# Four transposes of a routed block placed together, two of them into the banks of the product with v

### What is the reference?

```python
x = L0_attn_x                                  # 4 x 2048 x 512, f32
x = x + attention(layernorm(x))                # 16 heads of 32
n = layernorm(x)
gate = softmax(n @ Wg)                         # 8 experts
top_w, top_idx = top_2(gate), normalised
x = x + sum over the two chosen experts of top_w * (n @ We[expert])
```

### Which lines change?

TensorE transposes all four chunks of the routed block one after the other, right behind the second half of the scores. Chunks 0 and 1 go to the two banks of `pv`, chunks 2 and 3 to the two of `gp`; in the last two routed blocks the banks stay as they were. The outputs 4 and 5 are then projected in one go, followed by `logits` of chunks 0 and 1 and by the first product with v. The waits follow the new banks: the transposes wait for the last reads of `pv` and `gp`, and the first product with v waits until chunks 0 and 1 have been copied. ScalarE evacuates output 5 ahead of its copies of chunks 2 and 3 and not behind them. Iterations 1 to 14 run the new order; the last has an order of its own, which stays.

```diff
--- before.py
+++ after.py
@@ -292,6 +292,13 @@
             return pr[:, 0, 0:P], pr[:, 1, 0:RK]
         return flat[:, 0:P], flat[:, BANK:BANK + RK]
 
+
+    pv_banks = [pv[:, OCT // 2 * i:OCT // 2 * (i + 1)].rearrange("p t c w -> p (t c w)") for i in range(2)]
+
+    def t2_bank(r, c):
+        if isinstance(r, int) and r >= NB - 2:
+            return gp[:, 0 if r == NB - 1 else c % 2, :]
+        return pv_banks[c] if c < 2 else gp[:, c % 2, :]
 
     id_in = sem("id_in")
     w_in = [sem(f"w_in{w}") for w in range(3)]
@@ -579,8 +586,7 @@
             act.wait_ge(t2_ready, r * C + c + 1)
             if not (known(r) and r == 0 and c < 2):
                 act.wait_ge(lg_ready, r * C + c - 1)
-            bank = 0 if known(r) and r == NB - 1 else c % 2
-            nc.scalar.copy(xT2[:, c % 2].rearrange("p t r -> p (t r)"), gp[:, bank, :]).then_inc(xT2_done, 1)
+            nc.scalar.copy(xT2[:, c % 2].rearrange("p t r -> p (t r)"), t2_bank(r, c)).then_inc(xT2_done, 1)
 
         def gate_exponentials(r):
             act.wait_ge(gt, r * G_STEPS + 3)
@@ -615,11 +621,11 @@
             if projects:
                 evacuate(p, 4)
             exponentials(b, 1)
+            if projects:
+                evacuate(p, 5)
             if routes:
                 keep_chunk(r, 2)
                 keep_chunk(r, 3)
-            if projects:
-                evacuate(p, 5)
             upper_a(b, 0)
             if projects:
                 evacuate(p, 6)
@@ -1210,6 +1216,8 @@
             pe.wait_ge(diag_pool, b * NU + u + 1)
             if not (known(b) and b == 0 and u == 0):
                 pe.wait_ge(a_lo, b * NU + u)
+            if u == 0 and not (known(b) and (b == 0 or b == NB - 1)):
+                pe.wait_ge(xT2_done, (b - 1) * C + 2)
             for t in range(OCT):
                 for a in range(NA):
                     mm = pe.matmul(pv[a * D:(a + 1) * D, t, :, :], v4[:, a, t, :], diag[:, t * NA + a, :, :],
@@ -1238,6 +1246,10 @@
                 pe.wait_ge(xT2_done, r * C + c)
             elif last:
                 pe.wait_ge(added, NB * TPB)
+            elif not (known(r) and r == NB - 2):
+                if c == 0:
+                    pe.wait_ge(a_lo, (r + 1) * NU)
+                    pe.wait_ge(xT_lo, (r + 2) * C + C)
             elif c >= 2:
                 pe.wait_ge(xT2_done, r * C + c - 1)
             else:
@@ -1246,7 +1258,7 @@
                 if c == 0:
                     pe.wait_ge(ln2, r * LN_STEPS + LN_STEPS - TPB + t + 1)
                 mm = pe.transpose(
-                    gp[:, 0 if last else c % 2, t * P:(t + 1) * P], xn2[:, t, c * P:(c + 1) * P], ident[:, :])
+                    t2_bank(r, c)[:, t * P:(t + 1) * P], xn2[:, t, c * P:(c + 1) * P], ident[:, :])
             mm.then_inc(t2_ready, 1)
 
         def logits(b, r, c):
@@ -1310,17 +1322,13 @@
             if attends:
                 scores(b, 1, 0, OCT)
             if routes:
-                transpose2(r, 0)
-                transpose2(r, 1)
+                for c in range(C):
+                    transpose2(r, c)
             if projects:
-                project(p, 4, 5)
+                project(p, 4, 6)
             if routes:
                 logits(b, r, 0)
                 logits(b, r, 1)
-                transpose2(r, 2)
-                transpose2(r, 3)
-            if projects:
-                project(p, 5, 6)
             if attends:
                 times_v(b, 0)
             if routes:
```

### Where does the old version spend its time?

One profiled execution on the slowest core, in us unless ns is written; L12 is line 12 of the kernel. 1 busy time (PEld: TensorE's weight loads), 2 busy tenths in 40 slices (PEclk: granted clock), 3 DMA queues, 4 the chain that ended last, 5 costly groups with the idle time before them and its releaser, 6 DMA issues.

```text
span 1426.0 us, 31227 instructions
## 1 busy us (share of the span) xinstructions
PE 1371.1 (96%) x10480; PEld 1121.2 (79%) x10481; DVE 887.4 (62%) x2214; ACT 555.7 (39%) x967; POOL 475.2 (33%) x338
## 2 busy tenths in 40 slices
PE   6999999999999999999999999756999999999997
PEld 5888888888888888888888888645778888888886
DVE  5558666576586765856757657587655555555553
ACT  4446355364464553644545536343211111111111
POOL 2012232223322322233222232341365454544444
PEclk9999999999999999999999999977999999999999
DMA  6865767768678667576676675767799797888986
GB/s 230 220 164 169 234 195 211 211 189 266 202 209 254 187 208 207 173 239 201 189 227 163 222 206 145 241 223 187 149 242 204 154 175 157 172 168 158 172 167 98
DMA packets 207876, 277.57 MB, mean 195 GB/s; under 512 B 16272, under 2 KB 114960, under 8 KB 204944
## 3 DMA queue, kind: packets, MB, share of 16 engines
q1 hardware_dynamic: 177952, 206.52, 50.8%
q0 software_dynamic: 29808, 69.49, 22.7%
HBM read 133.01 MB, written 142.93 MB: 194 GB/s over the span
## 4 chain that ended last, share of the span: by engine, by line
PE 90%; issue 3%; DVE 3%; POOL 2%; DMA 1%; ACT 1%; POOLq 0%; SPq 0%; ACTq 0%
PE p_pr L1181 36%; PE p_ex_fo L1558 25%; PE p_gp L1230 11%; PE p_sc L1197 4%; PE p_ex_tp L1541 4%; PE p_pv L1215 4%; PE p_gp L1163 3%; PE p_gp L1248 2%; POOL xs_scratch L716 1%; PE p_sc L1266 1%; DVE s_w_lo L1008 1%; DMA s_ex_x<-xs_scratch 0%; DMA s_xin<-x 0%; DVE s_ex_xT L1495 0%; DMA xs_scratch<-s_xn,s_slot 0%
## 5 line engine op out<-in xcount | busy, mean ns | idle before, releaser
L1181 PE MATMUL p_pr<-s_xT,s_w_split 128*128 128x512 f32 x2304 | 548.2, 394 | 0.9 <-ACT s_outs L542 0.9
L1181 PEld LDWEIGHTS p_pr<-s_xT,s_w_split 128*128 128x128 f32 x2304 | 427.4, 188 | 94.7 <-issue 6.1
L1558 PE MATMUL p_ex_fo<-s_w_hi,s_ex_xT 128*128 x1080 | 372.2, 406 | 5.5 <-DVE s_ex_xT L1495 5.1
L1449 POOL DMA_INDIRECT out<-s_ex_y,s_row_of x135 | 208.4, 1543 | 241.8 <-issue 109.5
L1558 PEld LDWEIGHTS p_ex_fo<-s_w_hi,s_ex_xT 128*128 128x128 f32 x1080 | 204.6, 189 | 46.9 <-issue 6.5
L698 POOL TENSOR_TENSOR s_wts<-s_wts,s_total 128x1024 f32<-128x1024 f32 x32 | 75.6, 2363 | 426.9 <-DVE s_total L795 426.9
L1471 ACT CAST s_ex_xT<-p_ex_tp 128x512 fp32r<-128x512 f32 x135 | 79.1, 587 | 345.3 <-PE p_ex_tp L1541 345.3
L1558 PE MATMUL p_ex_fo<-s_w_lo,s_ex_xT 128*128 x540 | 212.4, 393 | 0.0
L716 POOL DMA_INDIRECT xs_scratch<-s_xn,s_slot x128 | 130.6, 1020 | 192.6 <-DVE s_slot L927 151.5
L1509 DVE TENSOR_SCALAR s_ex_y<-p_ex_fo,s_weight 128x512 f32<-128x512 f32 x135 | 101.3, 751 | 149.0 <-PE p_ex_fo L1558 136.1
L1230 PE MATMUL p_gp<-s_wo,s_a_split 128*128 128x512 f32 x768 | 183.5, 395 | 6.5 <-DVE s_x L826 5.7
(11 more groups left out here) (154 smaller groups left out, 1404.0 us busy)
## 6 DMA issues: line engine op xcount, KB each, us to landing
s_ex_x<-xs_scratch SPq DMA_DIRECT2D x135, 260.0 KB, 3.2
s_xin<-x SPq DMA_DIRECT2D x16, 1024.0 KB, 6.5
q_scratch<-s_outs SPq DMA_DIRECT2D x64, 256.0 KB, 6.1
s_q<-q_scratch SPq DMA_DIRECT2D x64, 256.0 KB, 4.4
k_scratch<-s_outs SPq DMA_DIRECT2D x64, 256.0 KB, 4.4
s_kdi<-k_scratch SPq DMA_DIRECT2D x64, 256.0 KB
v_scratch<-s_outs SPq DMA_DIRECT2D x64, 256.0 KB, 3.1
s_v<-v_scratch SPq DMA_DIRECT2D x64, 256.0 KB, 4.7
```

The costliest lines, as they stand in the source:

```text
L1181: mm = pe.matmul(pr[:, o % 2, :], w_split[:, sp_, w, c, f:f + P], xT[:, mp, c, :], start=(n == 0), stop=(n == 3 * C - 1))
L1449: pool.indirect_dma_start(out, bass.IndirectOffsetOnAxis(row_of[:, r:r + 1].bitcast(U32), 0), yout[:, r % Y_RING, :], None, compute_op=ALU ...
L1558: mm = pe.matmul(fo[:, r % PR_RING, :], xT[:, r % PR_RING, s_, c, :], w.rearrange("p e m -> p (e m)"), start=(k == 0), stop=(k == 3 * C - 1))
```

### What were the times without the change?

| what | value |
|---|---|
| time, median of 3 runs | 1429.84 us (1428.96 to 1432.69) |
| profiled execution, its own time | 1427.78 us |
| profiled execution, its span | 1426.0 us |
| TensorE (PE) busy | 1371.1 us, 96% of the span |
| VectorE (DVE) busy | 887.4 us, 62% |
| ScalarE (ACT) busy | 555.7 us, 39% |
| GpSimd (POOL) busy | 475.2 us, 33% |
| chain that ended last | PE 90%, issue 3%, DVE 3%, POOL 2%, DMA 1%, ACT 1% |
| TensorE clock granted, mean | 0.986 of full speed |

### Faster or slower?

New time over old: 0.9962, so close to no change.

| | before | after |
|---|---|---|
| time, median of 15 runs | 1429.72 us | 1424.8 us |
| ratio | | 0.9962, 95% interval 0.9953 to 0.9971 |
| profiled execution, its span | 1426.0 us | 1421.6 us |
| TensorE busy | 1371.1 us | 1367.2 us |

The changed kernel is 0.38% faster: by the ratio and its interval 5.4 us, 4.1 to 6.7; the two medians lie 4.9 us apart. The instruction counts of all engines are the same in both profiles (PE 10480, ACT 967, DVE 2214).

The account below looks back on a forecast made before the run. The prediction took TensorE to bound the kernel where the change acts; 14 blocks saving 0.28 us each, 3.9 us, gave 1425.9 us, 0.27% faster, with a range of 1422 to 1430 us.

Parts of the forecast that it names:

- TensorE bounds the stretch: In the block shown TensorE's groups follow without a wait; only fewer or cheaper TensorE instructions, or a new wait, move the end.
- fourteen blocks gain: Fourteen of the sixteen blocks are changed, each saving about 0.28 us, 3.9 us in all, on TensorE's path.
- each break of a run of large products costs 0.28 us: Two runs of 12 large products take 5.89 us together, an unbroken 24 takes 5.61; the break costs about 0.28 us.
- the small groups between only move: The 16 gate-score matmuls and 8 transposes between the two runs of 12, 1.42 us, change place only.
- the unbroken run from which the price was read: A run of 24 large products in the kernel before, 425.82 - 420.21 = 5.61 us by starts.
- The term: The forecast gain over the changed blocks: 14 x 0.28 = 3.9 us, all on TensorE's path.
- ScalarE's copies of chunks 2 and 3 come in time: After evacuation 5 the copies end near 418.9, the product with v near 419.4: about 0.5 us of slack.
- the feared wait: ScalarE 1.2 us later: last gate scores wait 0.7 us a block, net loss 14 x 0.4 = 6 us, 1436 us.
- within 0.3%: Outcome class for the kernel's time, chance 0.49; faster by over 0.3% had 0.42, slower by over 0.3% 0.09.

### Why the prediction came out in the right direction, with a gain too small

The main cause: TensorE loses time where a group with 128 weight columns meets one with 32, and the new order has two such changes fewer in each of 14 blocks. A block fell from 57.575 to 57.227 us, 0.348 us, and 14 blocks from 790.79 to 785.90 us in the traces, 4.89 us. The kernel went from 1429.72 to 1424.8 us, ratio 0.9962 (0.9953 to 0.9971).

- That TensorE bounds the stretch, so that only its own instructions or a new wait could move the end: right. TensorE's matmul rows have no idle time in the changed block, and what lies behind the changed blocks took 515.4 us before and 515.5 us after.
- That fourteen blocks gain, all on the path that sets the end: right.
- That each break of a run of large products costs 0.28 us, at the weight loads around it, and that the small groups between only move: this step failed, in its cause and in its size. The joined run saved 0.21 us and not 0.28: the unbroken run from which the price was read is followed by other full-width products and took 5.61 us, while the joined run is followed by gate scores and took 5.68 us. Nor did the small groups only move: another 0.12 us came from the first gate scores, which took 0.46 us right ahead of the product with v and 0.58 us ahead of transposes. With the run broken again by 8 transposes, which have the same 128 columns, the kernel took 1424.46 us and a block 57.235 us, against 1424.8 and 57.227 with the run unbroken: the break cost nothing. With the run left joined but those transposes put between the gate scores and the product with v, a block took 57.510 us and the kernel 1428.19 us: most of the gain was gone. With the run broken by the gate scores in their place, and ScalarE's copies back in their old order, a block took 57.669 us and the kernel 1430.73 us: all of it was gone. The term was 14 x 0.28 = 3.9 us and measured 14 x 0.35 = 4.9. That it came near is luck: the break that the change closes happens to hold both changes of width.
- That ScalarE's copies of chunks 2 and 3 come in time, with about 0.5 us to spare: right. From the end of the copies to the first matmul of the last gate scores the slack measured 0.38 us, so the feared wait, which would have made the kernel slower, did not arise. The forecast's own terms put the end of the copies at 417.0 + 0.69 + 1.06 = 418.75 and not at 418.9. Measured from the end of the joined run, the copies were done after 1.82 us, where the forecast's 418.9 allows 1.9, and the gate scores and the product with v after 2.20 us instead of 2.4.
- The forecast of 1425.9 us, with a range of 1422 to 1430, held the time, but "within 0.3%" was given the higher chance, and the gain was 0.38% (0.29 to 0.47%).

The Trainium skill says in "TensorEngine Tiling (Array Packing)", Key Properties, that a change of the tiling mode, as opposed to a change of tile, drains TensorE. In the stretch that was changed the traces agree with it: the weight loads pause 0.17 to 0.36 us at each change between 128 and 32 columns and nowhere else. Further on in the block they also pause 0.26 us between f32r products and bf16 matmuls that both have 128 columns. The price is from rows: a pair of such changes cost 0.28 us between gate scores, transposes and the product with v, and 0.44 us where gate scores stand between two runs of products.

What stays open is why pairs differ (0.28, 0.35 and 0.44 us). The rows show part of it at the borders: the second run of twelve took 2.99 us right behind gate scores and 2.93 us behind transposes. The pauses of the loads do not add up to the prices: the two that the change took away are 0.20 and 0.35 us long, and a block got 0.35 us shorter. No run measured a single change in one direction.

It also stays open whether the width itself is what costs, or something that goes with it. In this kernel every group of 32 columns consists of plain f32 matmuls, of which the trace has two records for each that the program issues (16 for the 8 gate scores of two chunks), and writes its outputs to 32 PSUM partitions at a time. The transposes and f32r products of 128 columns have one record each and write all 128. No run separates these differences from the width.

### What carries over to other kernels?

On a TensorE that never waits, count how often the order of its groups changes between narrow and full weight columns, and put groups of one width side by side: here two changes were worth 0.28 to 0.44 us, the time of one to two large products (0.23 us each, 5.61 us for 24). Eight transposes of full width stood in a run of large products at no cost (57.235 us a block against 57.227). To price a group, take the time from its start to the next one's start. The bracketed idle time on the weight loads tells where to look, as on the matmul rows of the same stretch no idle time shows at all; it is not the price.

### What did the runs show of the hardware that was not expected?

TensorE's matmul rows read as gapless while its weight loads pause 0.35 us ahead of a 32-column group that follows large products, and 0.17 to 0.20 us at the changes from 32 columns to transposes or products and from transposes to 32 columns. They pause 0.26 us from f32r products to bf16 matmuls of the same 128 columns too, where the products ahead of it took no longer than usual (2.72 us for twelve). A group's cost depends on what follows it: the same 16 gate-score matmuls took 0.46 us ahead of the narrow product with v and 0.57 to 0.58 us ahead of wide weights.
